# Redoing the start of a Mamba-plus-attention kernel: factors summed on TensorE, block 0's rows and exponentials moved up, one transfer of constants

**Trace summary.** How to read it: one execution, slowest core, us unless ns; L and a number is a source line. 1 busy time by engine, 2 the same in 40 slices (tenths; PEclk the granted TensorE clock), 3 DMA queues, 4 the chain that set the end, 5 groups by cost and what they waited for, 6 DMA issues and landing times. The chain is left out here.

```text
span 514.0 us, 9011 instructions; the slowest of 8 cores (506.9 to 514.0 us)
## 1 busy us (share of the span) xinstructions
PE 451.3 (88%) x3146; PEld 331.3 (64%) x3146; DVE 347.3 (68%) x720; ACT 248.6 (48%) x588; POOL 223.3 (43%) x254
## 2 busy tenths in 40 slices
PE   0696198879899988999879988999999999999996
PEld 0574066656587765777657767865667777777774
DVE  1797844798469896798866667535876666666543
ACT  2167213355636638465383434322545555555553
POOL 5207512275325752457536566313323344544430
PEclk9998658998689998899895889997999999999999
DMA  6540000000000000000000000003211222222000
GB/s 206 169 141 14 1 0 1 0 1 2 0 1 2 1 1 0 1 1 1 2 0 0 3 0 1 1 0 113 63 33 33 76 78 65 72 82 65 32 3 22
DMA packets 8782, 16.54 MB, mean 32 GB/s; under 512 B 2081, under 2 KB 5026, under 8 KB 8482
## 3 DMA queue, kind: packets, MB, share of 16 engines
q1 hardware_dynamic: 7728, 15.93, 9.9%
q10 hardware_dynamic: 1010, 0.03, 0.1%
HBM read 15.70 MB, written 0.26 MB: 31 GB/s over the span
## 5 line engine op out<-in xcount | busy, mean ns | idle before, releaser
L1868 DVE TENSOR_REDUCE part_max<-psum 128x1 f32<-128x512 f32 (+1 forms) x80 | 49.3, 632 | 30.9 <-PE psum L1596 23.5
L1758 ACT ACTIVATE probs<-psum 128x512 f32<-128x512 f32 (+1 forms) x80 | 44.3, 553 | 47.6 <-PE psum L1621 27.4
L1531 POOL TENSOR_TENSOR ex_lo<-ex_raw,ex_hi 128x768 fp32r<-128x768 f32 x22 | 41.1, 1867 | 46.9 <-ACT ex_hi L1730 46.9
L839 DVE SCALAR_TENSOR_TENSOR conv<-pre,conv_w,conv 128x512 f32<-128x512 f32 x60 | 52.0, 920 | 0.2
L500 POOL TENSOR_TENSOR scan<-scan,decay 128x512 f32<-128x512 f32 x16 | 30.4, 1901 | 34.5 <-DVE scan L920 34.5
L1250 PEld LDWEIGHTS psum<-scan 128*128 128x128 f32 x256 | 38.2, 228 | 9.9 <-issue 9.9
L103 PE MATMUL psum<-stage 128*128 128x512 f32 (+1 forms) x80 | 36.2, 452 | 3.3 <-DVE stage L815 3.0
L694 ACT ACTIVATE yT_hi<-psum 128x512 fp32r<-128x512 f32 x16 | 9.5, 596 | 58.5 <-PE psum L1261 58.5
L1250 PE MATMUL psum<-scan 128*128 128x64 f32 x256 | 37.0, 308 | 0.0
L510 POOL TENSOR_TENSOR yv<-yv,scan 128x512 f32<-128x512 f32 x16 | 20.4, 1274 | 37.3 <-DVE scan L939 37.1
L1635 PE MATMUL psum<-probs,values 128*32 128x128 f32 (+3 forms) x768 | 34.9, 256 | 0.0
(11 more groups left out here) (296 smaller groups left out, 1383.3 us busy)
## 6 DMA issues: line engine op xcount, KB each, us to landing
ex_raw<-in_experts SPq DMA_DIRECT2D x22, 384.0 KB, 3.1
x<-in_u SPq DMA_DIRECT2D x4, 512.0 KB, 9.6
zs<-in_factors SPq DMA_DIRECT2D x1, 1024.0 KB, 6.3
xc<-in_factors SPq DMA_DIRECT2D x1, 1024.0 KB, 9.8
xc<-in_w_xbc SPq DMA_DIRECT2D x1, 640.0 KB, 10.1
zs<-in_w_zdt SPq DMA_DIRECT2D x1, 520.0 KB, 9.0
k_parts<-in_w_out SPq DMA_DIRECT2D x1, 512.0 KB, 10.6
k_parts<-in_w_own SPq DMA_DIRECT2D x1, 274.0 KB, 8.1
```

The source lines that it names most:

```text
L839: nc.vector.scalar_tensor_tensor(conv[:, n, :], pre[:, n, w:w + BLK], conv_w[:, n, w:w + 1], conv[:, n, :], ALU.mult, ALU.add).then_inc(co ...
L1531: nc.gpsimd.tensor_tensor(w_lo[:, e % WRING, :], w_raw[:, e % RAWS, :], w_hi[:, e % WRING, :].bitcast(F32), ALU.subtract).then_inc(w_lo_re ...
L1758: nc.scalar.activation(probs[:, n % PRING, 0:w], psum[:, B_S + n % 2, 0:w], ACT.Exp, scale=float(DH) ** -0.5).then_inc(prob_ready, 1)
L1868: nc.vector.tensor_reduce(part_max[:, p % 2, sp % SPH, first // BANK:first // BANK + 1], psum[:, MAX_BANKS[u], 0:w], AX, ALU.max).then_inc ...
```

**Timings so far.**

- median of 3 runs: 515.02 us (514.22 to 516.84)
- the profiled execution: 515.76 us, span 514.0 us on its slowest core
- TensorE busy: 451.3 us, 88% of the span
- VectorE busy: 347.3 us, 68%
- ScalarE busy: 248.6 us, 48%
- GpSimd busy: 223.3 us, 43%
- mean granted TensorE clock, core 0: 0.911

**Reference program.**

```python
xn = layernorm(x)                                    # x: [2048, 256]
# mixer: zxbcdt = xn @ W_in.T; dt = softplus(... + dt_bias); causal conv of 4 taps; silu
# chunked state scan over 8 heads of 64, with exp of cumulated dt * A; y * silu(z); rms norm; @ W_out.T
# mixing:
mixed = einsum('btd,rde->bte', xn, factors)          # factors: [8, 256, 256], rank 8
mixed = mixed / sqrt(8) + bias
x = x + mixer(xn) + mixed
```

**Patch.**

- The 8 factors come in one transfer of 2 MB into the scan's buffers, which are not used yet, and TensorE sums them with 8 float32 matmuls by the identity into one PSUM bank, in pairs between other slots. GpSimd's three additions go.
- The mixing rows of block 0, and all four segment exponentials of chunks 0 and 1, run before chunk 0 and ahead of the SiLU of the channels.
- Seven small constants become one transfer. The first 512 tokens come in two transfers.
- TensorE runs filler matmuls into an unused bank while it waits for the first tokens.
- The statistics of tokens 1024 to 2047, and the low parts of `w_out` and `w_proj`, move from the prologue into chunk 0. GpSimd's split of `w_xbc` waits until VectorE has normalised block 0.

```diff
-    out += {(0, 1): block_slots(0)["mix"] + block_slots(1)["tr"], (0, 2): block_slots(1)["mix"]}.get((c, place), [])
+    out += {(0, 1): block_slots(1)["tr"], (0, 2): block_slots(1)["mix"]}.get((c, place), [])
-    return s["tr"] + s["dt"] + s["ch"] + s["cum"] + s["z"]
+    return s["tr"] + s["dt"] + s["ch"][:3] + s["cum"] + s["ch"][3:] + s["z"][:2] + s["mix"] + s["z"][2:]
...
+        factors = scan[:].rearrange("p (r n) -> p r n", r=RANK)
...
@@ sync
-            for half, ready, n, m in ((fac, zdt_lo_ready, 1, 0), (fac2, xbc_lo_ready, 2, RANK // 2)):
-                sp.wait_ge(ready, n)
-                sp.dma_start(half, a["factors"][:, m:m + RANK // 2, :]).then_inc(fac_in, 16)
+            sp.dma_start(x[:, CH:2 * CH, :], xv[:, CH:2 * CH, :]).then_inc(x_in[1], 16)
+            sp.dma_start(factors, a["factors"]).then_inc(fac_in, 16)
@@ gpsimd
+            pool.wait_ge(masks_set, 11)
+            first_scale(slice(0, CH), 2, 0)
+            pool.wait_ge(xn_ready, CH)
             pool.wait_ge(w_hi_ready, 2)
...
+            first_scale(slice(CH, 2 * CH), 4, 2)
             spread_lines(0)
-            first_scale(slice(CH, NT), NB + 2, 2)
-            pool.wait_ge(fac_in, 32)
-            nc.gpsimd.tensor_tensor(fac, fac, fac2, ALU.add).then_inc(fac_sum, 1)
-            nc.gpsimd.tensor_tensor(fac[:, 0:2, :], fac[:, 0:2, :], fac[:, 2:4, :], ALU.add).then_inc(fac_sum, 1)
-            nc.gpsimd.tensor_tensor(fac[:, 0, :], fac[:, 0, :], fac[:, 1, :], ALU.add).then_inc(fac_sum, 1)
             weigh(0)
...
@@ scalar
-            for dst, src in ((dt_bias[:], ...), (a_neg[:], ...), (conv_w[:], ...), (conv_b[:], ...), (d_skip[:], ...)):
-                act.dma_start(dst, src).then_inc(small_in, 16)
-            act.dma_start(seg_const[:], a["seg_const"]).then_inc(seg_in, 16)
-            act.dma_start(norm_w[:], a["norm_w"]).then_inc(norm_in, 16)
+            act.dma_start(small[:], a["small"]).then_inc(small_in, 16)
...
+            segment_exp(0, 0)
+            act.wait_ge(fac_mm, 1)
+            nc.scalar.activation(mix_hi[:, :, 0:D], psum[:, B_YO, :].rearrange(...), ACT.Copy, scale=float(RANK) ** -0.5).then_inc(mix_hi_ready, 1)
+            segment_exp(0, 1)
+            taken(slots_0["z"][:1])
+            segment_exp(1, 0)
+            taken(slots_0["z"][1:2])
+            segment_exp(1, 1)
             for k in range(XT):
                 conv_silu(0, k)
-            taken(slots_0["z"][:1])
-            segment_exp(0, 0)
-            taken(slots_0["z"][1:2])
-            segment_exp(0, 1)
             skip(0)
             taken(slots_0["z"][2:])
-            for q in range(2):
-                segment_exp(1, q)
@@ vector (prologue)
+            first_stats(1)
+            first_mean(range(CH, 2 * CH), 3)
             convolve(0, [0, 1])
+            cum_lines(0)
             convolve(0, [2])
             convolve(0, [3, 4])
-            cum_lines(0)
...
+            dve.wait_ge(mix_hi_ready, 1)
+            (mix_lo from psum B_YO)
+            first_norm(1)
+            z_silu(0, 0)
+            mixed_rows(0, 0)
+            z_silu(0, 1)
+            for t in range(1, CH):
+                mixed_rows(0, t)
             chunk_rows(0)
             chunk_weights(0)
-            first_norm(1)
-            for n in range(CH):
-                z_silu(0, n)
-            (mix_lo, wo_lo, pw_lo)
@@ vector, chunk 0
+                    (wo_lo, pw_lo)
+                    mixed_rows(1, 0)
+                    first_stats(2)
+                    mixed_rows(1, 1)
+                    first_stats(3)
+                    mixed_rows(1, 2)
+                    first_mean(range(2 * CH, NT), 6)
+                    mixed_rows(1, 3)
@@ tensor
+            def factor_sum(these):
+                for r in these:
+                    i = nc.tensor.matmul(psum[:, B_YO, :], ident[:], factors[:, r, :], start=r == 0, stop=r == RANK - 1)
+                    if r == RANK - 1:
+                        i.then_inc(fac_mm, 1)
+            def keep_warm(n, bank):
+                for _ in range(n):
+                    nc.tensor.matmul(psum[:, bank, :].rearrange("p (h l) -> p h l", h=BANK // P), s.ident_b[:],
+                                     never[:].unsqueeze(1).broadcast_to([P, BANK // P, P]), start=True, stop=True)
...
+            keep_warm(START_WARM[0], B_YD)
+            pe.wait_ge(stats_in, 1)
+            keep_warm(START_WARM[1], B_YD)
+            pe.wait_ge(rstd_first, 2)
+            keep_warm(START_WARM[2], B_YD)
+            ring(first["tr"][0])
+            keep_warm(2, B_YD)
+            ring(first["tr"][1])
+            keep_warm(4, B_YD)
+            for slot in first["dt"] + first["ch"][:3]:
+                ring(slot)
+            pe.wait_ge(fac_in, 16)
+            factor_sum(range(2))
+            for slot in first["cum"] + first["ch"][3:4]:
+                ring(slot)
+            factor_sum(range(2, 4))
+            ring(first["ch"][4])
+            factor_sum(range(4, 6))
+            segments(0, 0)
+            factor_sum(range(6, RANK))
+            segments(0, 1)
+            ring(first["z"][0])
+            segments(1, 0)
+            ring(first["z"][1])
+            segments(1, 1)
+            for slot in first["mix"]:
+                ring(slot)
             chunk_front(0)
-            ring(first["z"][2])
-            segments(0, 1)
-            ring(first["z"][3])
-            for q in range(2):
-                segments(1, q)
+            for slot in first["z"][2:]:
+                ring(slot)
```

More of the change, by code:

```diff
@@ L54 @@
 BROWS = 33
-FACTOR_STEPS = 3
-SMALL = 5
+SMALL = (NH, NH, NH, XT * TAPS, XT, KI, NH + 4)
 H, HKV, DH = 16, 4, 16
@@ L197 @@
 NC = T // P
+START_WARM = (6, 5, 5)
 STAGE_COLS = [XT * P, XT * P, ZDT, ZDT, BLK, BLK]
@@ L307, in mixer_phase @@
         mix_hi, mix_lo = sb("mix_hi", [P, KD, MIXW], F32R), sb("mix_lo", [P, KD, MIXW], F32R)
-        conv_w, conv_b = sb("conv_w", [P, XT, TAPS]), sb("conv_b", [P, XT])
-        norm_w = sb("norm_w", [P, KI])
-        dt_bias, a_neg, d_skip = sb("dt_bias", [P, NH]), sb("a_neg", [P, NH]), sb("d_skip", [P, NH])
+        small = sb("small", [P, sum(SMALL)])
+        dt_bias, a_neg, d_skip, conv_w, conv_b, norm_w, seg_const = (
+            small[:, sum(SMALL[:n]):sum(SMALL[:n + 1])] for n in range(len(SMALL)))
+        conv_w = conv_w.rearrange("p (k w) -> p k w", k=XT)
         rope_cos, rope_sin, rot, pj = s.key_cos, s.key_sin, s.key_rot, s.key_pj
@@ L339, in mixer_phase @@
         dt, dA = sb("dt", [P, 2, CH * NH]), sb("dA", [P, CH, 4, NH])
-        seg_const = sb("seg_const", [P, NH + 4])
         seg_head, seg_mine, seg_other, seg_round, seg_rest = (seg_const[:, 0:NH], *(seg_const[:, NH + n:NH + n + 1] for n in range(4)))
@@ L366, in mixer_phase @@
             "xbc_in", "zdt_in", "wo_in", "pw_in", "fac_in", "small_in", "rope_in", "phase2_in"))
-        norm_in, bias_raw_in, values_set, pick_in = sem("norm_in"), sem("bias_raw_in"), sem("values_set"), sem("pick_in")
-        masks_set, zeroed, a_exp, a_ready, wo_scaled, fac_sum = (sem(n) for n in (
-            "masks_set", "zeroed", "a_exp", "a_ready", "wo_scaled", "fac_sum"))
+        x_first, bias_raw_in, values_set, pick_in = [sem("x_in_0a"), x_in[0]], sem("bias_raw_in"), sem("values_set"), sem("pick_in")
+        masks_set, zeroed, a_exp, a_ready, wo_scaled, fac_mm = (sem(n) for n in (
+            "masks_set", "zeroed", "a_exp", "a_ready", "wo_scaled", "fac_mm"))
         w_hi_ready, zdt_lo_ready, xbc_lo_ready, out_lo_ready = sem("w_hi_ready"), sem("zdt_lo_ready"), sem("xbc_lo_ready"), sem("out_lo_ready")
         mix_hi_ready, bias_set = sem("mix_hi_ready"), sem("bias_set")
-        stats_in, rstd_first, seg_in = sem("stats_in"), sem("rstd_first"), sem("seg_in")
+        stats_in, rstd_first = sem("stats_in"), sem("rstd_first")
         own_set, wq_hi_ready = sem("own_set"), sem("wq_hi_ready")
@@ L417, in _ @@
             xv = a["u"].rearrange("(t p) d -> p t d", p=P)
-            for b in range(NB):
-                sp.dma_start(x[:, b * CH:(b + 1) * CH, :], xv[:, b * CH:(b + 1) * CH, :]).then_inc(x_in[b], 16)
-                if b == 0:
-                    sp.dma_start(zdt_raw, a["w_zdt"]).then_inc(zdt_in, 16)
-                    sp.dma_start(xbc_raw, a["w_xbc"]).then_inc(xbc_in, 16)
-            for half, ready, n, m in ((fac, zdt_lo_ready, 1, 0), (fac2, xbc_lo_ready, 2, RANK // 2)):
-                sp.wait_ge(ready, n)
-                sp.dma_start(half, a["factors"][:, m:m + RANK // 2, :]).then_inc(fac_in, 16)
+            for half in range(2):
+                tiles = slice(half * CH // 2, (half + 1) * CH // 2)
+                sp.dma_start(x[:, tiles, :], xv[:, tiles, :]).then_inc(x_first[half], 16)
+            sp.dma_start(zdt_raw, a["w_zdt"]).then_inc(zdt_in, 16)
+            sp.dma_start(xbc_raw, a["w_xbc"]).then_inc(xbc_in, 16)
+            sp.dma_start(x[:, CH:2 * CH, :], xv[:, CH:2 * CH, :]).then_inc(x_in[1], 16)
+            sp.dma_start(factors, a["factors"]).then_inc(fac_in, 16)
```

(120 more changed lines are left out.)

9 lines of the change are left out of this document (removed).

**Outcome.** Change in run time: -3.5%.

The changed kernel takes 497.54 us (median of 4 runs, 497.04 to 498.96). The ratio to the kernel before is 0.9652, 95% interval [0.9629, 0.9676]. That is 17.9 us of the 515.5 us that the kernel before takes beside it, inside the stated range of 484 to 500 us.

What follows compares the result with a forecast made beforehand. The prediction took a serial prologue up to block 1's transposes as the bound: 26 us gained, less 1 us for factor matmuls and 2 us for moved work, net 23 to 24 us, so 491.5 us, range 484 to 500 us.

Steps and rivals of the forecast that it cites:

- the prologue sets the time: Up to block 1's transposes at 79.47 us: a serial prologue, not TensorE's work, binds the kernel where the change acts.
- one for one: From block 1's transposes on: the time of the steady stage follows the end of the prologue in full.
- What goes by the transposes of block 1: Prologue and chunk 0's own work: 26 us go, against 1 us exposed for the eight factor matmuls.
- the 3.5 us foreseen: Chunk 0: its own work at full clock instead of 0.50 gives 3.5 us.
- The earlier start: Start of the kernel: earlier normalisation and the warm start of TensorE give 6 us.
- The 10 us of waiting: TensorE before the third segment matmul: about 10 of the 11.6 us of waiting go.
- the 2 us given back: Prologue: of the 8.4 us of mixing rows leaving chunk 0, about 2 come back as waits of VectorE.
- the 1 us of factor matmuls: TensorE in the prologue: eight factor matmuls, mostly under the convolution, cost 1 us exposed.
- VectorE was slowed by GpSimd: Prologue: VectorE's weighting of chunk 0 takes 4.08 us beside GpSimd's factor addition of 4.53 us, which the change removes.
- the work moved into chunk 0: VectorE in chunk 0: moved statistics and low parts cost about 5 us, of which 2 count as exposed.
- 23.5: Whole kernel: the net gain, given as 23 to 24 us, behind the forecast of 491.5 us.

**Why the prediction was right, and the step that failed.**

**The main cause.** The 17.9 us come from a prologue without its long wait and without its half-speed stretch. The kernel before had TensorE idle for 11.6 us while GpSimd added the factors beside VectorE, then 0.50 of the clock until 81 us, with block 0's mixing rows (8.4 us) in it. With the factors summed on TensorE in the prologue, nothing waits for GpSimd's additions, and those rows run in time in which TensorE would wait for the SiLU. The measured parts, each by its ratio to the kernel before, times 515.5 us:

- The factor sum alone, put into the kernel before: 510.1 us, ratio 0.9891, 5.6 us gained.
- All of the change but the new start (the first tokens in one transfer again, GpSimd's old order, no fillers): 504.28 us, ratio 0.977, 11.9 us gained. So this part of the start gives 6.1 us.
- All of the change but the place of block 0's mixing rows: 506.04 us, ratio 0.9811, 9.7 us gained. So their place gives 8.2 us. The rows need the summed factors, so this place is open only once the sum comes early.

Each is uncertain by 2 to 3 us, so their order of size is not shown. That they add up to 19.9 and not to 17.9 us is within that. The single transfer of constants and the exponentials ahead of the SiLU were not tried alone.

**One wait was not counted.** The kernel before also had TensorE idle for 4.25 us until 43.34 us, for GpSimd's last step on the cumulated decays:

```profile
43.34 0.38 PE L1223 MATMUL psum<-never,ident_b 128*128 128x512 bf16 x1 [4.25 <-POOL seg_right L489]
```

In the changed kernel those decays are done between the convolutions, and TensorE has no idle stretch over 1.41 us from 30 us to chunk 0. What this alone is worth was not measured.

**That the prologue sets the time was right.** The last chunk starts 18.5 us earlier and the span is 18.3 us shorter. On the slowest cores the shift at chunk 1, 18.6 us, goes to the end unchanged. Over all cores "one for one" holds only to within a few us: from chunk 1 to the last chunk they took 217 to 221 us before and 218 to 223 us after.

**What goes by the transposes of block 1 was right in sum.** Foreseen were 26 us less 1 us for the factor matmuls; measured were 24.9 us (79.47 to 54.55). Chunk 0's own matmuls, from the state matmul to the transposes without the mixing rows, took 7.2 us at 0.50 (63.86 to 71.07) and take 3.7 us at 1.00 (50.87 to 54.55): the 3.5 us foreseen. The earlier start was put at 6 us. The run with the start put back lost 6.1 us, but that agreement is partly luck: in the mean over the cores it shifted the last chunk by only 2.7 us, and the rest is the slowest core standing further from the others. The convolution starts 6.8 us earlier than before (30.80 to 24.01 us), and part of that comes from what was not put back. The 10 us of waiting, the 2 us given back and the 1 us of factor matmuls were not measured one by one.

**That VectorE was slowed by GpSimd was right.** The weighting of chunk 0 took 4.08 us beside GpSimd's additions. It takes 1.23 us with those alone taken away, and 1.21 us in the changed kernel. The Trainium skill, in "SBUF — State Buffer", section "SBUF: two separate sides", says that the port pair which VectorE and GpSimd share is a lock held for a whole instruction, not a split of bandwidth. The trace agrees: a subtraction of 16 columns took 2.35 us beside GpSimd's split of a weight, ending at 16.20 us as that split did at 16.17 us, and 0.18 us without it.

**The step that failed: the work moved into chunk 0.** The statistics and the low parts of two weights were counted as 5 us on VectorE, 2 us of them exposed, and time from block 1's transposes on was to follow one for one. Instead the lead fell from 24.9 us there to 18.6 us at chunk 1, 6.3 us. It was no matter of amount. VectorE stands 3.41 us for ScalarE's high part of `w_out` before it takes the first mixing row of block 1. TensorE finds both banks full and waits 4.17 us. Its clock is 0.50 after that, so the next two mixing rows start 2.13 us apart instead of 1.24 us. With the low parts put behind block 1's mixing rows, and all the moved work still in chunk 0, the stretch from the transposes to chunk 1 took 14.8 us, as in the kernel before (14.9 us), instead of 21.2 us. So the wait is the whole 6.3 us. The forecast was 491.5 us and the time 497.54 us, 6.0 us more. Of these 4.3 us (6.3 less the 2 counted) are this term. Half a us is the sum itself, since 26 less 1 less 2 is 23 and 23.5 was taken. The rest is no single term, and of the size of what the runs leave open.

**Giving it back would not have been free either.** With the low parts behind the rows, the 4.17 us wait was gone and chunk 1 started at 69.15 instead of 75.73 us, yet the kernel took 496.45 us, not told from 497.54. TensorE met the next limit, VectorE's 9.3 us of serial steps between block 1's last mixing row and chunk 1's output: it waited 3.12 us and worked at 0.50 for 6.6 us. With the statistics moved back to the prologue as well the kernel took 497.18 us. They had lain in waits of VectorE, and without them the four rows took only 0.6 us less.

**What to carry to other kernels.**

Price a shortened prologue at the first steady iteration, not at its own last instruction: here 24.9 us became 18.6 us within one chunk. Work moved off the prologue should be judged by what it waits for and by who waits behind it, not by its busy time: taking 3.4 us of statistics out again gained nothing measurable, while a 1.2 us subtraction that waited for another engine held TensorE for 4.2 us, and the clock was at half after it. Useful work that needs only early data fits well into a gap of TensorE: with the four mixing rows back in chunk 0 the kernel took 506.04 instead of 497.54 us, though their own work is 4.9 us. Without them TensorE waited 6.36 us before chunk 0 and worked at 0.53 after; 26 fillers in that gap kept the clock at 1.00 and brought chunk 0 some 3 us forward on one core, but the kernel's time, 504.89 us, was not told from 506.04.

**What the runs showed of the hardware beyond that.**

- Half clock followed short gaps, and not by their length alone. After gaps of 2.27 and 2.08 us close together, after one of 3.12 us and after one of 4.17 us the granted clock was 0.50; after single gaps of 1.41 and 1.66 us it stayed at 1.00. With both low parts and statistics moved out of the way, one wait of 1.92 us left 1.00 on core 6, and the same wait of 1.93 us on core 0 was followed, 1.2 us later, by 0.51 over 13.7 us of unbroken work. The Trainium skill, in "TensorE: Matmul & The Clock Gate", section "What's actually happening", has two levels, 1.2 and 2.4 GHz. The trace agrees: 128x512 matmuls in a row start 0.43 us apart (71.14 to 71.57 us in the changed kernel) or 0.23 us apart (22.31 to 22.54 us).
- The recorded clock and the pace of the matmuls can disagree at the start of an execution. In the kernel before the window 25 to 31 us has 1.00, but its 128x512 matmuls start 0.43 us apart until 30.2 us, the pace that goes with 0.50 elsewhere, and 0.23 us apart soon after:

```profile
25.00:31.00 6.00, 6.00 (x17) 4.71 (x17) 5.39 (x32) 1.98 (x5) 0.00 (x0) 1.00 0.95 326
```

```profile
28.90 0.63 PE L103 MATMUL psum<-stage 128*128 128x512 f32 x1
29.33 0.63 PE L104 MATMUL psum<-stage 128*128 128x512 f32 x1
...
30.99 0.40 PE L103 MATMUL psum<-stage 128*128 128x512 f32 x1
31.22 0.40 PE L104 MATMUL psum<-stage 128*128 128x512 f32 x1
```

- Fillers did not hold the clock through the whole start. Between 14 and 22 us the changed kernel has 0.57, though TensorE is busy for 7.95 of the 8 us, with matmuls of 8 columns for the first half:

```profile
14.00:22.00 8.00, 7.95 (x33) 7.21 (x34) 5.35 (x17) 1.14 (x3) 1.33 (x1) 0.57 0.99 307
```
